# Attention 0: the first head pair's q and k projected straight into operand rows, the other projections between its maxima tiles

## The chip, the cores and the metric

The kernel runs on one core of a Trainium2 chip, in one launch. The metric is the device time of an execution in microseconds. Engines are TensorE (PE, matmuls), VectorE (DVE), ScalarE (ACT), GpSimd (POOL), and SyncE (SP), which here only issues DMAs. Every engine works through its own list of instructions in order; semaphores tie the lists together.

## What is computed

Four blocks follow each other on a tensor x of 1024 x 256 in float32: attention with 16 heads (attention 0), a mixture of experts, causal attention, and a second mixture of experts. The change lies in attention 0 only:

```python
def lora_linear(x, W, b, Bm, Am):
    out = jnp.einsum('bld,od->blo', x, W) + b
    upd = jnp.einsum('blr,or->blo', jnp.einsum('bld,rd->blr', x, Bm), Am)
    return out + SCALING * upd
q = _split(lora_linear(x, Wq, bq, Bq, Aq))     # 16 heads of 16, 1024 rows
k = _split(lora_linear(x, Wk, bk, Bk, Ak))
v = _split(lora_linear(x, Wv, bv, Bv, Av))
scores = jnp.einsum('bhqd,bhkd->bhqk', q, k) * SCALE
attn = jax.nn.softmax(scores, axis=-1)
out = jnp.einsum('bhqk,bhkd->bhqd', attn, v)
...
x = x + _layernorm(L0_attn(_layernorm(x)))
x = x + _layernorm(L0_ffn(_layernorm(x)))
x = x + _layernorm(L1_attn(_layernorm(x)))
x = x + _layernorm(L1_ffn(_layernorm(x)))
```

## The kernel before

**Precision.** A float32 operand is split into a high part in the matmul's own format (F32R) and a low part, the rest. A product is three matmuls for each of the two chunks of 128 features (high x high, low x high, high x low), six in all (`product`, L555 in the trace).

**Operand rows.** For the scores each head takes 64 partitions: for each of its 16 features three rows (slots) with a high or low part, and a fourth. In q the fourth rows of some features hold the negative maximum of the query's scores, in k they hold ones at those places. With them in place one matmul gives score minus maximum. A head pair is two heads, 128 partitions, one 1024-column slice of `q0_t` and of `k0_t`; there are 8 pairs (`PAIRS`). A unit is a pair and one half (512) of the queries; 16 units.

**Start and weights.** SP loads the adapters, x, and the raw weights, and then some constants. TensorE forms the adapters' product (L277), VectorE the effective weights `weff` (`weights_eff`, L486), ScalarE and VectorE their high and low parts (`weights_hi` L492, `weights_lo` L497), in the order k, q, v, o (`WORDER`). Norm `pre0` gives `xn`, its transpose is split into `xhi` and `xlo` (L406, L417).

**Projections (`Project0`).** Eight units of q and k (`units0`: which of q and k, which 128 outputs, which half of the rows; the four of k first) run one after another on TensorE, with PSUM banks 4 to 7 in turn; ScalarE takes the high part (L645), VectorE the low part (L652), into `parts0`. Then come the eight tiles of v (L661 adds the bias). The `parts0` have a feature per partition, not the row layout above, so SP stores them into the scratch tensors `scr_q` and `scr_k` in DRAM (`store_rows`, L575), and GpSimd loads them back as rows (`load_rows`, L581). `items0` is the list of these round trips, in the order of need: k (all 1024 columns), then q (first half) of pair 0, of pair 1, of pairs 2 and 3, 4 and 5, 6 and 7; then q's second half. `LOAD0_AT` says ahead of which unit GpSimd issues which load: six ahead of the loop. Four pairs of semaphores go round, so item n is stored after item n - 4 has been loaded. `between(14, 4, ...)` is a block of 14 matmuls (L294) whose result nobody reads, between the projections and attention.

**Attention (`attention`).** `ring` is a list of PSUM jobs in order of due time, banks 0 to 3 in two slots. A job is a maxima tile (`scores`, L800: 128 queries x 512 keys of two heads, VectorE takes the maximum in L924), a `rows` job (L812) or an output transpose. After a unit's eight maxima tiles VectorE forms `nmd` (L930), GpSimd splits it (`split_max`, L750 and L752), TensorE transposes it, ScalarE evacuates it (L880), and GpSimd places it in the fourth rows by a DMA (`place_max`, L758), and then issues the loads due at that unit. The steps themselves are `scores_t` (L831: 128 keys x 512 queries of two heads), ScalarE's exponential (L890), and `pv` (L849), two steps later. Unit 0's eight tiles and its rows job stand ahead of everything; then unit 1's first five tiles, then scoresT of step 0, and so on. A tile of a slot waits for the maximum of the tile two before it.

## Time and profile before

| | us |
|---|---|
| median of 3 runs | 924.19 (923.71 to 926.01) |
| the profiled execution | 920.87 |
| its span (first to last instruction) | 918.7 |
| TensorE busy | 853.9 (93% of the span) |
| VectorE busy | 585.5 (64%) |
| ScalarE busy | 466.2 (51%) |
| GpSimd busy | 358.4 (39%) |
| mean granted clock of TensorE | 0.959 |

Times in the rows below count from the span's start. The chain of waits is the work that ended last, followed back from the end: at each step to what released it. In a timeline the bracket gives the idle time of the engine just before, and who ended it; an entry "x8" merges eight instructions in a row. The clock in the windows view is the share of full speed that TensorE was granted: 1.00 is 2.4 GHz, 0.50 is 1.2 GHz.

### The profile page before, as it was taken

Reading aid. Unit: us, or ns where it says so; the run is one execution under the profiler, and the core shown is the slowest. Engines: PE = TensorE matmul, PEld = TensorE weight load, DVE = VectorE, ACT = ScalarE, POOL = GpSimd, SP = SyncE. Lnnn points to the kernel's source line nnn. Section 1 sums busy time; section 2 is a strip of 40 time slices with the busy share of each in tenths; the row PEclk is TensorE's granted clock in tenths of the full one; section 3 lists DMA queues with packets and bytes.
Section 4 is the critical chain, followed back from the end, with each engine's and each line's share of the span. In section 5 each row is a group of like instructions: output and inputs, shape, how many; then the busy total and the mean of one; then the engine's idle time right before and its main releaser. Section 6 shows DMA issues by size and latency. Waiting matters only on the chain.

```text
span 918.7 us, 14116 instructions
## 1 busy us (share of the span) xinstructions
PE 853.9 (93%) x5196; PEld 558.0 (61%) x5196; DVE 585.5 (64%) x892; ACT 466.2 (51%) x905; POOL 358.4 (39%) x448
## 2 busy tenths in 40 slices
PE   7879999999879999998899999898999999999994
PEld 5623333333668677776644443377788888888883
DVE  5689999994376777765567777355644544544444
ACT  4137888888465646632046676744433333333423
POOL 3221114420115445334245455330336555655632
PEclk9859999999999999998869999997999999999998
DMA  8877720100002000000983000000111011010001
...
DMA packets 22184, 49.02 MB, mean 53 GB/s; under 512 B 5252, under 2 KB 9540, under 8 KB 20836
## 3 DMA queue, kind: packets, MB, share of 16 engines
...
## 4 chain that ended last, share of the span: by engine, by line
PE 67%; DVE 15%; ACT 6%; issue 5%; DMA 4%; POOL 2%; SPq 1%; ACTq 0%; DVEq 0%; POOLq 0%
PE PS L555 37%; PE PS L849 10%; PE PS L831 9%; DVE mx L924 6%; PE PS L800 5%; ACT pt L890 3%; DVE stats L333 2%; DMA q_t<-scr_q 1%; DVE f_g L1341 1%; PE PS L805 1%; PE PS L819 1%; ACT g_hi L1249 1%; DMA wraw<-in_w_attn 1%; PE PS L812 1%; DVE x_res L389 1%
## 5 line engine op out<-in xcount | busy, mean ns | idle before, releaser
L924 DVE TENSOR_REDUCE mx<-PS 128x2 f32<-128x1024 f32 (+1 forms) x224 | 246.6, 1109 | 38.1 <-PE PS L800 17.3
L890 ACT ACTIVATE pt<-PS 128x512 f32<-128x512 f32 x448 | 222.9, 550 | 88.5 <-PE PS L831 88.5
L1836 DVE TENSOR_TENSOR m_glo<-m_g,m_ghi 128x512 fp32r<-128x512 f32 x64 | 82.6, 1290 | 127.6 <-ACT m_ghi L1816 127.6
L849 PE MATMUL PS<-pt,vaug 128*32 128x256 f32 (+1 forms) x1664 | 140.2, 387 | 1.9 <-ACT o_t L899 0.9
L1852 POOL TENSOR_TENSOR m_sw<-m_s,wb 128x512 f32<-128x512 f32 x64 | 82.7, 1292 | 138.2 <-ACT m_s L1682 112.3
L1682 ACT ACTIVATE m_s<-PS 128x512 f32<-128x512 f32 x64 | 38.3, 598 | 166.4 <-PE PS L555 166.4
L831 PE MATMUL PS<-q_t,k_t 64*128 64x512 f32 x448 | 108.8, 481 | 7.7 <-ACT pt L890 6.2
L800 PE MATMUL PS<-k_t,q_t 64*128 64x512 f32 (+1 forms) x448 | 97.5, 432 | 9.1 <-DVE mx L924 7.1
L831 PEld LDWEIGHTS PS<-q_t,k_t 64*128 64x128 f32 x448 | 43.1, 187 | 102.0 <-ACT pt L890 83.9
L555 PE MATMUL PS<-xhi,w_hi 128*128 128x512 f32 x256 | 100.9, 394 | 0.0
L555 PE MATMUL PS<-xhi,w_lo 128*128 128x512 f32 x256 | 100.6, 393 | 0.0
L555 PE MATMUL PS<-xlo,w_hi 128*128 128x512 f32 x256 | 100.6, 393 | 0.0
L849 PEld LDWEIGHTS PS<-pt,vaug 128*32 128x32 f32 x1664 | 35.8, 108 | 59.2 <-ACT pt L890 37.8
L1610 POOL TENSOR_TENSOR w_lo<-stage,w_hi 128x1024 fp32r<-128x1024 f32 x24 | 61.8, 2573 | 3.6 <-ACT w_hi L1603 3.1
L1384 POOL TENSOR_TENSOR f_sw<-f_s,wb 128x512 f32<-128x512 f32 x24 | 32.1, 1338 | 75.3 <-ACT wb L1222 43.8
L800 PEld LDWEIGHTS PS<-k_t,q_t 64*128 64x128 f32 x448 | 46.1, 201 | 25.0 <-DVE mx L924 16.6
L555 PEld LDWEIGHTS PS<-xhi,w_hi 128*128 128x128 f32 x256 | 48.8, 190 | 10.4 <-DVE m_g L1832 0.4
L555 PEld LDWEIGHTS PS<-xhi,w_lo 128*128 128x128 f32 x256 | 48.7, 190 | 10.2
L555 PEld LDWEIGHTS PS<-xlo,w_hi 128*128 128x128 f32 x256 | 48.6, 190 | 10.3
L758 POOL DMA_DIRECT2D q_t<-nmt x32 | 19.5, 610 | 86.6 <-ACT nmt L880 86.4
L555 PE MATMUL PS<-m_ghi,w_hi 128*128 128x512 f32 x128 | 50.1, 391 | 0.2 <-DVE m_glo L1836 0.2
L555 PE MATMUL PS<-m_glo,w_hi 128*128 128x512 f32 x128 | 49.8, 389 | 0.0
...
## 6 DMA issues: line engine op xcount, KB each, us to landing
...
k_t<-scr_k POOLq DMA_DIRECT2D x8, 256.0 KB, 4.3
scr_k<-parts SPq DMA_DIRECT2D x8, 256.0 KB, 3.8
q_t<-scr_q POOLq DMA_DIRECT2D x8, 256.0 KB, 7.7
...
```

Source lines behind the costliest of these rows:

```text
L555: m = pe.matmul(ps, w(c), x(c), start=start and k == 0, stop=stop and k == n - 1)
L758: pool.dma_start(q_t[SLOTS:SLOTS + 97:32, p, HALF * qh:HALF * qh + HALF], nmt[:, v % 2, :])\
L800: m = pe.matmul(PS[:, 2 * (n % 2) + par, 0:w], q_t[rows, p, HALF * qh + P * qt:HALF * qh + P * qt + P], k_t[rows, keys_of(p), HALF * kh:HA ...
L831: m = pe.matmul(PS[:, 4 + (2 * s + par) % 3, q0:HALF], k_t[rows, keys_of(p), P * kt:P * kt + P], q_t[rows, p, HALF * qh + q0:HALF * qh + H ...
L849: m = pe.matmul(PS[32 * j:32 * j + 32, 7, lo - 256 * half:256], vaug[:, kt, w:w + 32], pt[:, s % 4, par, lo:hi], start=kt == 0, stop=s + 1 ...
L890: act.activation(pt[:, s % 4, par, q0:HALF], PS[:, 4 + (2 * s + par) % 3, q0:HALF], ACT.Exp, scale=0.25).then_inc(s_e, 1)
L924: dve.tensor_reduce(mx[:, u % 4, qt:qt + 5:4, kh], PS[:, 2 * (n % 2):2 * (n % 2) + 2, 0:w], AX.X, ALU.max).then_inc(s_max, 1)
L1384: pool.tensor_tensor(f_sw[:, j % 2, :], f_s[:, j % 2, :], wb0[:, q % 2, n - 2, :], ALU.mult)\
L1610: pool.tensor_tensor(w1[e % 2][1][:, piece, :], raw1[e % 2][:, c], w1[e % 2][0][:, piece, :].bitcast(F32), ALU.subtract).then_inc(s_w1l, 1)
L1682: act.activation(m_s[:, k % 3, :], PS[:, 4 + k % 2, :], ACT.Silu).then_inc(s_f1s, 1)
L1836: dve.tensor_tensor(m_glo[:, k % 3, :], m_g[:, k % 2, :], m_ghi[:, k % 3, :].bitcast(F32), ALU.subtract)\
L1852: pool.tensor_tensor(m_sw[:, k % 3, :], m_s[:, k % 3, :], wb1[:, e, HALF * (r // I1):HALF * (r // I1) + HALF], ALU.mult).then_inc(s_f1p, 1)
```

## The change

Pair 0 no longer goes through DRAM for k and for the first half of q. `pair_hi` and `pair_lo` write, for k and q, a weight tensor of 128 columns whose columns are already in the order of the operand rows (each feature's weights three times, the fourth column zero; `wr_hi`, `wr_lo`, zeroed by GpSimd at the start). `straight_product` then gives k's first half, q's first half, and k's second half in row layout in PSUM. ScalarE writes `low_rows`, the high part in the low slots and zero elsewhere (by a scale and a bias per partition from the new table `rep0`), and VectorE writes PSUM plus bias minus `low_rows` straight into `k0_t` and `q0_t`.

The first straight and unit products stand ahead of attention; the other seven unit products, with VectorE's low parts, and the eight value products now stand inside attention: `Head0` is called after each ring job. The filling matmuls are gone, and `v_ready` is waited for only ahead of step 0. `bank_free` makes a product wait until the last job in its PSUM bank has been read. `items0` loses its pair 0 entries and cuts q's second half into four; `LOAD0_AT` moves loads behind place_max.

```diff
+            sp.dma_start(rep0[:], a["rep0"]).then_inc(s_rep, 16)
...
+            pool.memset(wr_hi[:].bitcast(F32), 0.0).then_inc(s_cst_b, 1)
+            pool.memset(wr_lo[:].bitcast(F32), 0.0).then_inc(s_cst_b, 1)
...
+    def pair_rows(m):
+        return weff[:, m, :, :].rearrange("p c (r x) -> p (c r) x", r=2)[:, :, 0:HD].unsqueeze(3).broadcast_to([P, 2 * NC, HD, SLOTS])
+    def pair_weights(w, m):
+        return w[:, m, :, :].rearrange("p c (r d s) -> p (c r) d s", r=2, s=SLOTS + 1)[:, :, :, 0:SLOTS]
+    def pair_hi(act, n):
...
+        act.activation(pair_weights(wr_hi, m), pair_rows(m), ACT.Copy).then_inc(s_wrh, 1)
+    def pair_lo(dve, n):
...
+        dve.tensor_tensor(pair_weights(wr_lo, m), pair_rows(m), pair_weights(wr_hi, m).bitcast(F32), ALU.subtract)\
+            .then_inc(s_wrl, 1)
...
+    straight0 = [(1, 0), (0, 0), (1, 1)]
+    jobs0 = [("straight", n) for n in range(len(straight0))] + [("unit", n) for n in range(len(units0))] \
+        + [("value", n) for n in range(NT)]
+    def job_bank(j):
+        return 4 + j % 2 if j < 4 else 4 + (j - 2) % 4
+    VALUES_FIRST = 3
+    def straight_product(pe, n):
+        op, hf = straight0[n]
+        pe.wait_ge(s_wrl, 2 - op)
+        pe.wait_ge(pre0.features.lo, pre0.features.base + 2 * hf + 2)
+        bank_free(pe, jobs0.index(("straight", n)))
...
+    def unit_product(pe, n):
+        op, m, hf = units0[n]
+        pe.wait_ge(s_wlo, 2 - op)
+        pe.wait_ge(pre0.features.lo, pre0.features.base + 2 * hf + 2)
+        bank_free(pe, jobs0.index(("unit", n)))
...
+    def unit_low(dve, n):
...
+        dve.scalar_tensor_tensor(parts0[2 * op + m][:, 1, h], PS[:, bank_of("unit", n), :], bqk[:, op, m:m + 1],
+                                 parts0[2 * op + m][:, 0, h].bitcast(F32), ALU.add, ALU.subtract).then_inc(s_qk0l, 1)
+        if n in (3, 5):
+            weights_lo(dve, 2 + (n - 3) // 2)
...
+    class Head0:
+        def tensor(pe, n):
+            if n < len(units0) - 1:
+                unit_product(pe, n + 1)
+            elif n == len(units0) - 1:
+                for t in range(VALUES_FIRST):
+                    value_product(pe, t)
+            elif n == len(units0):
+                for t in range(VALUES_FIRST, NT):
+                    value_product(pe, t)
+        def vector(dve, n):
+            if n < len(units0) - 1:
+                unit_low(dve, n + 1)
+            elif n == len(units0) - 1:
+                for t in range(NT):
+                    value_add(dve, t)
...
-            weights_lo(dve, 0)
-            weights_lo(dve, 1)
+            pair_lo(dve, 0)
+            pair_lo(dve, 1)
             pre0.split_one(dve, 0)
             pre0.split_one(dve, 1)
-            weights_eff(dve, (2, 3))
+            weights_lo(dve, 0)
...
-    groups0 = [(0, 1), (1, 2), (2, 4), (4, 6), (6, 8)]
-    items0 = [(op, p0, p1, 0, 2 - (op == 0)) for p0, p1 in groups0 for op in (1, 0)] + [(0, 0, 4, 1, 2), (0, 4, 8, 1, 2)]
+    groups0 = [(1, 2), (2, 4), (4, 6), (6, 8)]
+    items0 = [(op, p0, p1, 0, 2 - (op == 0)) for p0, p1 in groups0 for op in (1, 0)] + [(0, p, p + 2, 1, 2) for p in range(0, PAIRS, 2)]
-    LOAD0_AT = {-1: (0, 1, 2, 3, 4, 5), 1: (6, 7), 3: (8, 9), 4: (10,), 5: (11,)}
+    LOAD0_AT = {-1: (0,), 0: (1, 2, 3), 1: (4, 5), 2: (6, 7), 4: (8,), 5: (9, 10), 6: (11,)}
...
         def scalar(act):
+            act.wait_ge(s_rep, 16)
+            for n, (op, hf) in enumerate(straight0):
+                act.wait_ge(s_pairp, n + 1)
...
+                act.activation(low_rows[:, n % 2, :], PS[:, bank_of("straight", n), :], ACT.Identity,
+                               bias=rep0[:, 2, op:op + 1], scale=rep0[:, 0, op:op + 1]).then_inc(s_pairh, 1)
+                if n == 0:
+                    weights_hi(act, 1)
+            weights_hi(act, 2)
+            weights_hi(act, 3)
...
         def vector(dve):
+            for n, (op, hf) in enumerate(straight0):
+                dve.wait_ge(s_pairh, n + 1)
+                dve.scalar_tensor_tensor((q0_t, k0_t)[op][:, 0, HALF * hf:HALF * hf + HALF], PS[:, bank_of("straight", n), :],
+                                         rep0[:, 1, op:op + 1], low_rows[:, n % 2, :].bitcast(F32), ALU.add, ALU.subtract)\
+                   .then_inc(s_pair, 1)
+                if n == 0:
+                    weights_lo(dve, 1)
+                if n == 1:
+                    weights_eff(dve, (2, 3))
+            unit_low(dve, 0)
...
-    stages.append(between(14, 4, free_after_project0))
```

Three places show the moved work. First TensorE, where attention begins. In the kernel before, the last value product, the filling matmuls (`sel`), and maxima tiles (`k_t,q_t`):

```order
L294 MATMUL PS<-sel 128x512 [waits qk0_lo,consts_ready]
L294 MATMUL PS<-sel 128x512 x13
L800 MATMUL PS<-k_t,q_t 128x512 [waits qk0_in0,qk0_in1,v0_ready,consts_ready]
L800 MATMUL PS<-k_t,q_t 128x512 x3
L800 MATMUL PS<-k_t,q_t 128x512 [waits att0_tile_max]
L800 MATMUL PS<-k_t,q_t 128x512
```

In the changed kernel the last matmuls of unit 0, a maxima tile (two matmuls), the six of unit 1, a tile, and unit 2:

```order
L584 MATMUL PS<-xhi,wqkv_lo 128x512
L584 MATMUL PS<-xlo,wqkv_hi 128x512
L907 MATMUL PS<-k_t,q_t 128x512 [waits first_pair_ready]
L907 MATMUL PS<-k_t,q_t 128x512
L584 MATMUL PS<-xhi,wqkv_hi 128x512 [waits w_eff,features_lo,w_eff_lo]
L584 MATMUL PS<-xhi,wqkv_lo 128x512
L584 MATMUL PS<-xlo,wqkv_hi 128x512
L584 MATMUL PS<-xhi,wqkv_hi 128x512
L584 MATMUL PS<-xhi,wqkv_lo 128x512
L584 MATMUL PS<-xlo,wqkv_hi 128x512
L907 MATMUL PS<-k_t,q_t 128x512 x2
L584 MATMUL PS<-xhi,wqkv_hi 128x512 [waits w_eff,features_lo,w_eff_lo]
```

The tiles have moved ahead of the units, one product behind each; the value products now follow the eighth tile.

Second VectorE at the same place, before: the last low parts (`parts`), the value additions, the tile maxima (`mx`):

```order
L652 SCALAR_TENSOR_TENSOR parts_0_57<-PS,bqk,parts_0_57 128x512 [waits qk0_hi]
L652 SCALAR_TENSOR_TENSOR parts_1_58<-PS,bqk,parts_1_58 128x512 [waits qk0_hi]
L661 TENSOR_TENSOR vaug<-PS,bv_b 128x16x16 [waits v0_product,consts_ready]
L661 TENSOR_TENSOR vaug<-PS,bv_b 128x16x16 [waits v0_product] x7
L924 TENSOR_REDUCE mx<-PS 128x2 [waits att0_scores] x8
L930 TENSOR_REDUCE nmd<-mx 128x8 [waits att0_tile_max]
```

And in the changed kernel, from k's second half of pair 0 on:

```order
L771 SCALAR_TENSOR_TENSOR k_t<-PS,rep_86,low_rows 128x512 [waits first_pair_hi]
L693 SCALAR_TENSOR_TENSOR parts_2_59<-PS,bqk,parts_2_59 128x512 [waits qk0_hi]
L1035 TENSOR_REDUCE mx<-PS 128x2 [waits att0_scores]
L693 SCALAR_TENSOR_TENSOR parts_3_60<-PS,bqk,parts_3_60 128x512 [waits qk0_hi]
L1035 TENSOR_REDUCE mx<-PS 128x2 [waits att0_scores]
L693 SCALAR_TENSOR_TENSOR parts_2_59<-PS,bqk,parts_2_59 128x512 [waits qk0_hi]
L1035 TENSOR_REDUCE mx<-PS 128x2 [waits att0_scores]
L693 SCALAR_TENSOR_TENSOR parts_3_60<-PS,bqk,parts_3_60 128x512 [waits qk0_hi]
L504 TENSOR_TENSOR wqkv_lo<-weff,wqkv_hi 128x512 [waits w_eff_hi]
L1035 TENSOR_REDUCE mx<-PS 128x2 [waits att0_scores]
```

A low part now stands between each two tile maxima, and twice a weight split.

Third GpSimd's queue. Before, from the first load of q rows on (`scr_q`; the k load of pair 0 stands ahead of it):

```order
L581 DMA q_t<-scr_q 64x512 [waits qk0_stored1]
L581 DMA q_t<-scr_q 64x512
L581 DMA k_t<-scr_k 64x1024 [waits qk0_stored2]
L581 DMA k_t<-scr_k 64x1024
L581 DMA q_t<-scr_q 64x512 [waits qk0_stored3]
```

In the changed kernel, from its first load of rows (k of pair 1) on:

```order
L610 DMA k_t<-scr_k 64x1024 [waits qk0_stored0,scratch_pads_stored,consts_ready]
L610 DMA k_t<-scr_k 64x1024
L857 CAST nmp<-nmd 128x2x4 [waits att0_unit_max]
L859 TENSOR_TENSOR nmp<-nmd,nmp 128x2x4 [waits att0_max_split]
L865 DMA q_t<-nmt 4x4x128 [waits att0_max_evacuated]
L610 DMA q_t<-scr_q 64x512 [waits qk0_stored1,first_pair_ready]
L610 DMA q_t<-scr_q 64x512
L610 DMA k_t<-scr_k 64x2x1024 [waits qk0_stored2]
L610 DMA k_t<-scr_k 64x2x1024
L610 DMA q_t<-scr_q 64x2x512 [waits qk0_stored3]
```

Of the six pairs of loads that stood ahead of the first `nmp` one is left; q of pair 1 stands behind the maxima's DMA (`nmt`).

## Rows read from the trace of the kernel before

**Rows 1.** Busy time by engine in 90 to 190 us; columns as in the profile's windows view

```profile
core 0: us, PE busy (x) PEld busy (x) DVE busy (x) ACT busy (x) POOL busy (x), PEclk, DMA share, GB/s
90.00:190.00 100.00, 98.49 (x901) 36.41 (x893) 92.96 (x100) 81.20 (x164) 30.40 (x53) 1.00 0.30 65
```

**Rows 2.** Chain of waits, 0 to 60 us: start us, us, what

```profile
27.32 4.09 DMA scr_k<-parts
...
33.83 6.03 DMA q_t<-scr_q
...
51.54 5.23 DMA q_t<-nmt
```

**Rows 3.** Timeline of TensorE: start us, us, operation, count, idle before and releaser

```profile
16.99 0.77 PE L555 MATMUL PS<-xhi,wqkv_hi 128*128 128x512 f32 x1 [0.52 <-DVE xlo L417]
...
20.51 0.40 PE L555 MATMUL PS<-xlo,wqkv_hi 128*128 128x512 f32 x1
...
29.59 0.28 PE L555 MATMUL PS<-wqkv_hi,xhi 128*128 128x256 f32 x1
...
35.34 3.35 PE L294 MATMUL PS<-sel 96*128 96x512 f32 x14
40.00 0.72 PE L800 MATMUL PS<-k_t,q_t 64*128 64x512 f32 x4 [1.30 <-DMA q_t<-scr_q]
...
42.94 0.79 PE L800 MATMUL PS<-k_t,q_t 64*128 64x512 f32 x2 [0.34 <-DVE mx L924]
...
56.81 0.79 PE L831 MATMUL PS<-q_t,k_t 64*128 64x512 f32 x2 [0.77 <-DMA q_t<-nmt]
...
58.30 0.79 PE L831 MATMUL PS<-q_t,k_t 64*128 64x512 f32 x2 [0.27 <-ACT pt L890]
```

**Rows 4.** Timeline of VectorE, 0 to 80 us

```profile
14.36 1.28 DVE L497 TENSOR_TENSOR wqkv_lo<-weff,wqkv_hi 128x512 fp32r<-128x512 f32 x2
...
25.07 0.75 DVE L652 SCALAR_TENSOR_TENSOR parts<-PS,bqk,parts 128x512 fp32r<-128x512 f32 x1 [0.61 <-ACT parts L645]
25.74 0.68 DVE L497 TENSOR_TENSOR wqkv_lo<-weff,wqkv_hi 128x512 fp32r<-128x512 f32 x1
...
40.53 9.14 DVE L924 TENSOR_REDUCE mx<-PS 128x2 f32<-128x1024 f32 x8 [4.56 <-PE PS L800]
49.71 0.17 DVE L930 TENSOR_REDUCE nmd<-mx 128x8 f32<-128x16 f32 x1
51.71 5.75 DVE L924 TENSOR_REDUCE mx<-PS 128x2 f32<-128x1024 f32 x5 [1.83 <-PE PS L800]
...
61.05 1.23 DVE L924 TENSOR_REDUCE mx<-PS 128x2 f32<-128x1024 f32 x1 [0.26 <-PE PS L800]
62.31 0.17 DVE L930 TENSOR_REDUCE nmd<-mx 128x8 f32<-128x16 f32 x1
...
65.79 7.00 DVE L924 TENSOR_REDUCE mx<-PS 128x2 f32<-128x1024 f32 x6 [0.63 <-PE PS L800]
```

**Rows 5.** Timeline of ScalarE, one evacuation of a product

```profile
21.63 0.69 ACT L645 ACTIVATE parts<-PS,bqk 128x512 fp32r<-128x512 f32 x1 [0.94 <-PE PS L555]
```

**Rows 6.** Timeline of GpSimd's DMA issues, 40 to 52 us

```profile
40.87 1.03 POOL L581 DMA_DIRECT2D q_t<-scr_q  x2 [2.25 <-DMA scr_q<-parts]
...
51.54 0.63 POOL L758 DMA_DIRECT2D q_t<-nmt  x1 [1.11 <-ACT nmt L880]
```

**Rows 7.** Timeline of SP, stores of q rows of one pair

```profile
28.62 2.55 SPq L575 DMA_DIRECT2D scr_q<-parts  x4
```

**Rows 8.** DMA issues in 33.2-36, 40-44, 47-51: count, KB each, us to landing

```profile
q_t<-scr_q POOLq DMA_DIRECT2D x2, 128.0 KB, 5.9
...
q_t<-scr_q POOLq DMA_DIRECT2D x2, 128.0 KB, 4.3
...
q_t<-scr_q POOLq DMA_DIRECT2D x2, 256.0 KB, 8.2
```

**Rows 9.** Busy time, then granted TensorE clock (last but two), in two stretches

```profile
62.00:64.00 2.00, 2.00 (x13) 0.59 (x5) 1.64 (x4) 0.49 (x1) 0.38 (x2) 0.50 0.00 0
64.00:66.00 2.00, 2.00 (x21) 0.73 (x20) 1.37 (x2) 1.11 (x4) 0.97 (x2) 0.80 0.00 0
```

More of the change, by code:

```diff
@@ new lines, in bank_of @@
+    def bank_of(kind, n):
+        return job_bank(jobs0.index((kind, n)))
+    VALUES_FIRST = 3
[4 more added lines that the diff above has]
+        bank_free(pe, jobs0.index(("straight", n)))
+        h = slice(HALF * hf, HALF * hf + HALF)
+        product(pe, PS[:, bank_of("straight", n), :], lambda c: wr_hi[:, op, c, :], lambda c: wr_lo[:, op, c, :],
+                lambda c: xhi[:, c, h], lambda c: xlo[:, c, h], NC).then_inc(s_pairp, 1)
@@ L1916, in host @@
     d["bqk"] = np.stack([f(A + "b" + m).reshape(NC, P).T for m in "qk"], axis=1)
+    rows = np.zeros((2, P, 3), np.float32)
+    for op, (m, low) in enumerate((("q", 1), ("k", 2))):
+        for p in range(P):
+            r, c, slot = p // ROW, p % ROW // (SLOTS + 1), p % (SLOTS + 1)
+            bias = f(A + "b" + m)[P * r + c] if slot < SLOTS else np.float32(op == 1 and c % (HD // 2) == 0)
+            rows[op, p] = (1, bias, bias) if slot == low else (0, bias, 0)
+    d["rep0"] = rows.transpose(1, 2, 0)
     d["bvo"] = np.stack([f(A + "bv"), f(A + "bo")])
```

130 lines of the change are left out of this document (78 added, 52 removed).

## The prediction, made before the changed kernel ran

> **What bounds the kernel now.** I read four views of the profile, in this order. The sum over a long stretch inside attention 0, from 90 to 190 us, shows TensorE busy 98.5 of 100 us [rows 1]: from there on TensorE is the bound, and nothing of the change lies behind it but some stores and loads. So a gain made ahead of it is carried to the end as a plain shift, if nothing there becomes late. The chain of waits of the first 60 us shows what sets that shift [rows 2]: after the products a round trip through DRAM (scr_k stored, 4.09 us; k and q rows loaded, 6.03 us for the last load), then the eight maxima tiles of the first head pair, then a DMA of 5.23 us that places the maxima, then the first step. TensorE's timeline [rows 3] says how much of this the change can move: the first product starts at 16.99, the first maxima tile only at 40.00 (after 14 filling matmuls and a wait for q_t<-scr_q), the first scoresT at 56.81 after a wait for the maxima. VectorE's timeline [rows 4] gives the two dates by which I measure the shift: unit 0's maxima end at 49.88 (49.71 + 0.17), unit 1's at 62.48 (62.31 + 0.17). After that unit 2 is bound by VectorE's eight tiles, with the same pattern in both kernels. What moves 62.48 moves the end.
>
> **Start of the new chain.** The bias table is one more DMA issue ahead of x and the weights on SP, about 0.5 us, and shifts xn by as much. The two weight splits ahead of xlo shrink from 512 to 192 elements a partition. The 512 ones took 1.28 for two [rows 4]; I estimate 0.3 each. That saves 0.6: the first product starts at 17.0 as before, the added DMA and the smaller split cancel. The zero fills of wr_hi and wr_lo (512 elements each) run on GpSimd while it waits for VectorE's first moments: free; in its way they would cost below 1 us each.
>
> **The three straight products.** Eight matmuls took 3.5 us from 16.99 to 20.51, 0.44 apart; the next forty took 9.1, 0.23 apart [rows 3]. So the first product, of six, takes 2.9 with its tail, a warm one 1.5. ScalarE's evacuation takes 0.69 [rows 5], VectorE's 0.75 [rows 4]. First k product 17.0 to 19.9, ScalarE to 20.7, VectorE to 21.45. The q product ends at 21.6, ScalarE 22.3, VectorE 23.1. The third product (k, second half) shares a bank with the first and waits for 21.45: it ends at 23.0, ScalarE 23.85. VectorE stands in between with two weff (1.2, as the pair of splits, [rows 4]) until 24.3, so k's second half is ready at 25.05 and the first maxima tile runs on TensorE at 25.1 instead of 40.00. The bound is now the order on VectorE. It does unit_low(0) first: ScalarE must have done two weight casts and that unit's high part (25.75), so unit_low(0) ends at 26.5, and the first tile maximum starts there instead of at 40.53.
>
> **The interleave.** Between tile maxima VectorE now has seven unit_low and two weights_lo. A tile maximum takes 9.14 / 8 = 1.14 back to back; a unit_low 0.68, the spacing of 25.07 and 25.74; a weights_lo 0.68 [rows 4]. So 9.1 + 9 x 0.68 + 0.17 for nmd, and 0.1 for the first wait: 15.5 us, and unit 0's maxima end at 42.0 instead of 49.88. TensorE needs per tile six matmuls of 0.23 and two of at most 0.25, 1.9, against VectorE's 1.82, and may run two tiles ahead: they are about level, and I take VectorE's sum. Gain so far: 7.9 us.
>
> **What takes it back.** Unit 1's tiles need q of pair 1. Before, GpSimd issued that load at 40.87 [rows 6], ahead of all maxima. Now it stands behind place_max(0). From the end of nmd to place_max were 1.66 us (49.88 to 51.54), its issue is 0.63, and two loads are issued in 1.03 [rows 6]: the second starts 2.8 us after nmd, at 44.8. Its store is in time: SP can start it when unit 5 is split (36.4), the four stores are issued in 2.55 [rows 7] and land within 4.1 [rows 2], so at 43.1. The load itself has rows at both ends: 5.9 us for two such loads with a k load right ahead in the same queue, 4.3 for two with stores beside them, 8.2 for twice the size behind more [rows 8]. Here k of pair 1 was issued 5 us earlier, but SP's stores go on and a 1 MB k load follows 1 us behind; I take 5.0, between 4.3 and 5.9: q lands at 49.8, TensorE needs 0.5 to 0.8 to the first maximum, VectorE starts unit 1 at 50.5. Before, it started at 51.71 [rows 4]. Of 7.9 us won, 1.2 are left. The eight value products, moved here too, took 5.75 us from 29.59 to 35.34 [rows 3], 0.72 each; five of them and VectorE's additions fit into the hole of 8.5 us between 42.0 and 50.5 and cost nothing; were the load instant, they would cost up to 3.6.
>
> **Unit 1.** Before, it took from 51.71 to 62.48, 10.8 us, as the first scoresT waited for the maxima's DMA until 56.81 and the last three tiles stood behind it, spaced as the scoresT are, 1.49 apart (56.81 to 58.30) instead of 1.14 [rows 3, 4]. Now that DMA, issued at 43.7, has landed by 49 even at 5.23 us, and scoresT(0) follows tile 12 directly: 4.1 us after the unit's start (the third maximum, 3.4, and tile 12's own matmuls), against 5.1 before. The last tile's maximum starts 4.24 after scoresT(0) as before (61.05 - 56.81), so the unit takes 4.1 + 4.24 + 1.23 + 0.2 = 9.8. Another 1.0. **Sum:** unit 1's maxima end at 50.5 + 9.8 = 60.3 instead of 62.48, 2.2 us earlier. q of pairs 2 and 3 must be there at 58.8: its stores' issue ends near 44.7, they land by 49, and at 8.2 us [rows 8] it lands at 57.7, with 1.1 to spare. The removed 14 matmuls (3.35 us, [rows 3]) lay in a wait and give nothing. The further stores (q's second half in four pieces, not two) lie beside attention.
>
> **The clock, weighed.** Ahead of the first tile TensorE idled 1.30 us, then did two matmuls per 1.13 us (0.79 and 0.34 idle); its granted clock was 0.50 (1.2 GHz) still in 62 to 64, and came back in 64 to 66, after TensorE had worked without a gap [rows 3, 9]. The new kernel has an idle hole of about 4 us right before the same sparse tiles, so I give it the same low clock there. The Trainium skill, page TensorE: Matmul & The Clock Gate, section "HAM oscillation — how this bites in real kernels", says that a wait for a DMA between batches of matmuls throttles the engine, so that the next batch starts slow. The trace agrees with its 0.50 behind the gap at 40; by that rule the new hole brings the low clock too, and a gain above 2.2 us by the clock, rival (a) below, falls away.
>
> **Result.** The profiled execution took 920.87 us with a span of 918.7, 3.3 below the median of 924.19. The sum gives a span of 916.5; the same 2.2 off the median is 922.0. A measurement of this kernel can tell about 0.3%, 2.8 us, from no change, so my likeliest case counts as "same". With the load at 4.3 the gain is 2.9, with 5.9 it is 1.3.
>
> **Rivals.** (a) Faster than that. The q load lands in 4.3 us, and the clock stays at 2.4 GHz through the hole or returns before unit 1's last tiles. Then the spacing of 1.49 becomes 1.14 to 1.24 (0.6 for two), and the stalls of the next two tiles vanish (they need 2.3 us and took 62.48 to 65.79: 1.0, [rows 4]): 2.2 + 0.7 + 0.6 + 1.0 = 4.5, so 919.7. For it: TensorE is busy nearly all the time from 17 to 46; against: the hole. Chance 0.30. The Trainium skill, page DMA: Bandwidth & Descriptors, section "Anatomy of one DMA — SWDGE (gpsimd) path", gives about 2.0 us fixed and the rest by bandwidth for a DMA alone; by that, as an estimate, 256 KB would land in 2.6 us and the sum would be 4.6. The rows of such loads, 4.3 and 5.9, stand against it. (b) Slower. The interleave runs with TensorE at 1.2 GHz spacing, as the first 3.5 us of products do [rows 3], because the straight products leave short gaps (near 21.5, 23.1 and 24.7). Six matmuls of 0.44 and a tile of 0.6 are 3.2 us a step instead of 1.83, 1.4 more per tile. The 2.2 us are gone after less than two such tiles; from four on the kernel is slower by over 0.3%, and with all eight it is 11 - 2.2 = 8.8 slower, 933. Against it: the same products came to 0.23 spacing at 20.51 and kept it. Chance 0.12. (c) The q load of pair 1, or of pairs 2 and 3, is late, as the 8.2 us row says: 3.2 us more, 1.0 slower than before, 925.2, still "same". Chance 0.10.
>
> **Numbers.** Forecast 0.48, of which I count 0.05 beyond 2.8 us; (a) 0.30, (b) 0.12, (c) 0.10. Faster 0.35, same 0.53, slower 0.12. Predicted 922.0. The range 919.2 to 926.0 holds the forecast with its bounds of 4.3 and 5.9 us, most of (a), and (c), and leaves most of (b) out.
>
> **What would show it.** First tile maximum on VectorE near 26.5, and nmd of unit 0 near 42.0: past 46, it is (b). TensorE and VectorE idle for q_t<-scr_q for 4 us or more, ending near 49.8: before 48.5, it is (a). Unit 1's nmd at 60.3. A granted clock of 1.00 from 24 to 44 and of 0.50 around 52. From 90 us on, each unit's nmd 2.2 us earlier than before, at the same distance. I am wrong altogether if units 2 to 7 wait for q or k rows, or if that distance changes.

## The result and the profile after

| | before | changed kernel |
|---|---|---|
| first comparison, median of 20 and 20 runs | 922.79 us (918.37 to 930.05) | 917.69 us (913.81 to 922.22) |
| ratio | | 0.995 (95%: 0.9929 to 0.9971) |
| second comparison, 17 and 12 further runs | 920.03 us | 918.80 us |
| ratio | | 0.9971 (0.9946 to 0.9996) |
| profiled execution of the first, its span | 920.87, 918.7 us | 913.81, 912.1 us |

The kernel is faster, by 0.5% in the one comparison and by 0.3% in the other; neither interval reaches 1. The prediction, 922.0 with a range from 919.2 to 926.0, lies above both medians, and both medians lie below its range. Of the 4.3 us by which the first one misses it, 1.4 are the reference (the kernel before itself came to 922.79, not 924.19) and 2.9 are the gain: 5.1 us where 2.2 were forecast. In the second comparison the gain was 1.2 us between the medians but 2.7 between the means (921.19 and 918.45), so a median of such a spread is itself uncertain by a microsecond or more. Over all runs of the two kernels in this document, 80 of the one before (more than half of them taken beside e4 to e9) and 32 of the changed one, the means are 921.3 and 918.1 us, 3.2 apart: taken together, the gain is nearer to the 2.2 of the forecast than to 5.1. The experiments have to explain both the wrong size and the spread.

TensorE is still the bound in the steady part, as in [rows 1]. The windows view of the kernel after, then its chain of waits, where a store and a load of q rows stand, as a store and a load do in [rows 2], but of pairs 2 and 3:

```profile
90.00:190.00 100.00, 98.73 (x901) 36.47 (x899) 93.17 (x101) 81.46 (x164) 33.96 (x57) 1.00 0.20 50
```

```profile
45.49 3.27 DMA scr_q<-parts
...
49.61 7.76 DMA q_t<-scr_q
```

TensorE's timeline after, against [rows 3]:

```profile
16.54 0.77 PE L584 MATMUL PS<-xhi,wr_hi 128*128 128x512 f32 x1
...
20.35 0.40 PE L584 MATMUL PS<-xhi,wr_hi 128*128 128x512 f32 x1
...
24.71 0.49 PE L907 MATMUL PS<-k_t,q_t 64*128 64x512 f32 x2 [0.15 <-DVE k_t L771]
...
26.74 0.50 PE L907 MATMUL PS<-k_t,q_t 64*128 64x512 f32 x2
...
48.50 0.73 PE L907 MATMUL PS<-k_t,q_t 64*128 64x512 f32 x4 [1.87 <-issue]
...
53.17 0.63 PE L938 MATMUL PS<-q_t,k_t 64*128 64x512 f32 x2
...
57.46 0.79 PE L907 MATMUL PS<-k_t,q_t 64*128 64x512 f32 x2 [0.26 <-DMA q_t<-scr_q]
```

The first tile ran at 24.71 instead of 40.00, a tile and a product took 2.03 us together (24.71 to 26.74), and unit 1 began at 48.50. VectorE's timeline after, against [rows 4], with ScalarE's new evacuation in a fence of its own:

```profile
26.20 1.22 DVE L1035 TENSOR_REDUCE mx<-PS 128x2 f32<-128x1024 f32 x1
27.57 0.75 DVE L693 SCALAR_TENSOR_TENSOR parts<-PS,bqk,parts 128x512 fp32r<-128x512 f32 x1 [0.16 <-ACT parts L764]
...
41.91 0.17 DVE L1041 TENSOR_REDUCE nmd<-mx 128x8 f32<-128x16 f32 x1
...
46.66 0.42 DVE L702 TENSOR_TENSOR vaug<-PS,bv_b 128x256 f32<-128x256 f32 x1 [0.29 <-PE PS L584]
49.03 8.02 DVE L1035 TENSOR_REDUCE mx<-PS 128x2 f32<-128x1024 f32 x7 [1.95 <-PE PS L907]
...
58.50 0.17 DVE L1041 TENSOR_REDUCE nmd<-mx 128x8 f32<-128x16 f32 x1
58.59 1.22 DVE L1035 TENSOR_REDUCE mx<-PS 128x2 f32<-128x1024 f32 x1
60.46 1.23 DVE L1035 TENSOR_REDUCE mx<-PS 128x2 f32<-128x1024 f32 x1 [0.66 <-PE PS L907]
```

```profile
19.54 0.78 ACT L754 ACTIVATE low_rows<-PS,rep 128x512 fp32r<-128x512 f32 x1 [2.18 <-PE PS L584]
```

Unit 0's maxima end at 42.08 (41.91 + 0.17), unit 1's at 58.67; before, at 49.88 and 62.48. GpSimd's timeline after, against [rows 6], and the landing time of the load at 44.28, against [rows 8]:

```profile
38.19 1.30 POOL L610 DMA_DIRECT2D k_t<-scr_k  x2 [18.52 <-DMA scr_k<-parts]
...
43.63 0.65 POOL L865 DMA_DIRECT2D q_t<-nmt  x1 [1.01 <-ACT nmt L991]
44.28 1.06 POOL L610 DMA_DIRECT2D q_t<-scr_q  x2
...
49.04 1.17 POOL L610 DMA_DIRECT2D q_t<-scr_q  x2 [2.00 <-DMA scr_q<-parts]
```

```profile
q_t<-scr_q POOLq DMA_DIRECT2D x2, 128.0 KB, 3.5
```

The load that sets unit 1's start landed in 3.5 us, not in 5.0 (the median of its two DMAs; the later one, issued at 44.81, took 3.6). The clock (last but two), against [rows 9]:

```profile
48.00:50.00 2.00, 0.73 (x4) 0.33 (x4) 0.97 (x1) 0.00 (x0) 0.96 (x2) 1.00 0.92 239
50.00:52.00 2.00, 1.06 (x4) 0.47 (x4) 2.00 (x3) 0.00 (x0) 0.21 (x1) 0.71 1.04 346
52.00:60.00 8.00, 7.14 (x30) 2.88 (x28) 7.58 (x8) 3.25 (x6) 0.39 (x2) 0.50 1.11 296
60.00:62.00 2.00, 2.00 (x15) 0.66 (x13) 1.23 (x1) 1.22 (x3) 0.45 (x1) 0.73 0.90 197
62.00:64.00 2.00, 1.91 (x17) 0.65 (x15) 1.71 (x2) 1.74 (x4) 2.00 (x5) 1.00 0.35 56
```

**Where the 6.6 us between the two spans lie.** Attention 0's last maxima come 3.75 us earlier (216.71 and 212.96). A further 2.85 come later, in code that is the same in both kernels. I read the ends of five stretches in the trace of every kernel: attention 0's last nmd, the last step of the norm behind the first experts (413.76 before), of the norm behind the causal attention (two instructions, 611.85 and 614.73), and the end of the span. In us:

| kernel | unit 0 ends | unit 1 ends | unit 2 ends | attention 0, last nmd | norm to norm | 2nd norm to end | span |
|---|---|---|---|---|---|---|---|
| before | 49.88 | 62.48 | 73.00 | 216.71 | 198.09 | 303.97 | 918.7 |
| changed | 42.08 | 58.67 | 69.47 | 212.96 | 196.93 | 302.12 | 912.1 |
| e0 (changed, again) | 42.09 | 58.61 | 71.01 | 214.51 | 200.41 | 303.76 | 918.7 |
| e1 | 43.05 | 60.25 | 71.08 | 214.53 | 196.95 | 302.06 | 913.6 |
| e2 | 41.26 | 61.35 | 72.70 | 216.14 | 200.25 | 303.08 | 919.5 |
| e3 | 42.73 | 59.11 | 69.71 | 213.22 | 199.69 | 302.05 | 916.1 |
| e4 | 50.58 | 62.04 | 72.81 | 216.26 | 199.65 | 302.11 | 919.1 |
| e7 | 42.45 | 58.25 | 72.34 | 215.83 | 199.67 | 302.05 | 918.8 |
| e5 | 43.20 | 56.85 | 69.36 | 212.82 | 209.68 | 301.99 | 924.5 |
| e6 | 43.32 | 57.61 | 67.66 | 211.10 | 206.73 | 302.10 | 919.9 |
| e8 | 43.04 | 57.32 | 67.37 | 210.86 | 196.93 | 302.06 | 909.9 |
| e9 | 42.41 | 59.16 | 71.86 | 215.37 | 196.94 | 302.02 | 915.6 |

The stretch from norm to norm holds the causal attention; apart from e8 and e9 no kernel differs there from the one before, and it took from 196.93 to 209.68 us. That column is why a single span says little about this change, and why the columns left of it are the ones to compare. Over the repeated runs, too, the time goes with the mean granted clock: the fastest run of the changed kernel's first comparison (913.81 us) had 0.971 and the slowest (922.22) 0.959; of the kernel before, 917.77 us had 0.966 and 930.05 had 0.948. The start scatters too: the first product began between 16.54 and 17.12 us over all these traces.

### The profile page after: what moved, and what is told of

Same layout as the page of the kernel before. It is cut to its first block, busy times and chain, and to the rows that moved or that the text cites. A ratio compares the mean times of both kernels' runs of the same rounds, so it can differ in the third digit from the quotient of the medians.

```text
span 912.1 us, 14145 instructions
## 1 busy us (share of the span) xinstructions
PE 851.1 (93%) x5200; PEld 553.9 (61%) x5200; DVE 587.4 (64%) x897; ACT 469.0 (51%) x910; POOL 360.7 (40%) x450
## 4 chain that ended last, share of the span: by engine, by line
PE 67%; DVE 14%; ACT 6%; issue 4%; DMA 4%; POOL 2%; SPq 2%; ACTq 0%; DVEq 0%; POOLq 0%
PE PS L584 37%; PE PS L956 10%; PE PS L938 9%; PE PS L907 5%; DVE mx L1035 4%; ACT pt L1001 2%; DMA q_t<-scr_q 2%; DVE stats L340 2%; SPq L604 1%; DVE f_g L1454 1%; PE PS L926 1%; DMA scr_q<-parts 1%; PE PS L912 1%; ACT g_hi L1362 1%; DMA wraw<-in_w_attn 1%
## 5 line engine op out<-in xcount | busy, mean ns | idle before, releaser
L584 PE MATMUL PS<-m_ghi,w_hi 128*128 128x512 f32 x128 | 50.1, 391 | 0.2 <-DVE m_glo L1949 0.2
L584 PE MATMUL PS<-m_glo,w_hi 128*128 128x512 f32 x128 | 49.8, 389 | 0.0
```

The source lines that it names most:

```text
L584: m = pe.matmul(ps, w(c), x(c), start=start and k == 0, stop=stop and k == n - 1)
```

## The experiments

The first five kernels below and e5 tell apart what set unit 1's start; e3, e6, e8 and e9 ask what the clock costs. e1, e2, e3, e4 and e7 ran once each, so they are compared by the milestones of the table and not by their time. "Unit 0's end to unit 1's first maximum" is called the hole.

**e0, the changed kernel once more**, no edit.

> The changed kernel once more, beside the kernel before on the same chip. Theory: the change itself is a shift of 3.8 us, complete at the end of unit 1's maxima (58.67 against 62.48 us); the further 2.8 us by which the two profiled spans differ are scatter of the part behind it. Then unit 0's maxima end again at 42.1 and unit 1's at 58.7, within 0.3, while the length from there to the end of the span differs from the 853.4 us of the first profile by a microsecond or more. Rival: the change also shortens the later part; then that length comes out at 853.4 again within 0.5.

918.80 us against 920.03. From unit 1's end to the end of the span it took 860.1 us, not 853.4, as the theory of scatter wants. The hole was 6.88 us (42.09 to 48.97), the changed kernel's first trace had 6.95: the early part repeats to a tenth up to unit 1's end. Unit 2 does not: 12.40 us instead of 10.80. Its first tile waited 0.76 us for q of pairs 2 and 3 (TensorE's timeline of e0; the changed kernel's first trace has 0.26), and the clock came back in 64 to 66, not in 60 to 62 (windows view of e0, second fence):

```profile
57.90 0.79 PE L907 MATMUL PS<-k_t,q_t 64*128 64x512 f32 x2 [0.76 <-DMA q_t<-scr_q]
```

```profile
62.00:64.00 2.00, 2.00 (x16) 0.70 (x12) 0.75 (x2) 1.00 (x2) 2.00 (x4) 0.50 0.17 30
64.00:66.00 2.00, 2.00 (x20) 0.84 (x16) 1.54 (x2) 1.17 (x3) 0.97 (x2) 0.92 1.12 250
```

So attention 0's part of the gain was 2.2 us here (216.71 - 214.51) and 3.75 in the first trace. The causal attention then took 2.3 of it back (200.41 - 198.09), and the span was that of before.

**e1, pair 1's q load ahead of the maxima's split.**

```diff
-    LOAD0_AT = {-1: (0,), 0: (1, 2, 3), 1: (4, 5), 2: (6, 7), 4: (8,), 5: (9, 10), 6: (11,)}
+    LOAD0_AT = {-1: (0, 1), 0: (2, 3), 1: (4, 5), 2: (6, 7), 4: (8,), 5: (9, 10), 6: (11,)}
...
-        if v == 0:
+        if v == -1:
             pool.wait_ge(s_pair, len(straight0))
```

> The load of pair 1's q rows is issued ahead of the loop instead of behind place_max(0). Theory: its store has landed by about 43.6, so the load goes out 0.7 us earlier, and place_max, now behind it, has slack (its rows are needed at 53): unit 1's maxima end at 58.0 instead of 58.7. Rival: GpSimd, now waiting for the store, holds place_max back and step 0 becomes late: unit 1 ends at 58.7 or later.

The hole grew to 7.85 us (43.05 to 50.90), and unit 1 ended at 60.25, not at the 58.0 of the theory; the rival had the date right, but not the way. GpSimd had to wait for the store, and the split of the maxima stood behind that wait; TensorE's rows job waited for the split, and five value products stood behind the rows job. They ran partly at 1.2 GHz (0.21 us apart instead of 0.12). GpSimd, then TensorE, then VectorE, each from e1's timeline:

```profile
43.38 1.03 POOL L610 DMA_DIRECT2D q_t<-scr_q  x2 [2.96 <-DMA scr_q<-parts]
44.45 0.19 POOL L857 CAST nmp<-nmd 128x8 fp32r<-128x8 f32 x1
```

```profile
45.07 0.27 PE L919 MATMUL PS<-ident,nmp 128*16 128x128 f32 x1 [2.43 <-POOL nmp L859]
...
50.36 0.73 PE L907 MATMUL PS<-k_t,q_t 64*128 64x512 f32 x4
```

```profile
50.47 0.42 DVE L702 TENSOR_TENSOR vaug<-PS,bv_b 128x256 f32<-128x256 f32 x1 [0.29 <-PE PS L584]
50.90 9.14 DVE L1035 TENSOR_REDUCE mx<-PS 128x2 f32<-128x1024 f32 x8
```

What follows: the cover of the value products, which the prediction costed at nothing, ends only 1.4 us ahead of unit 1's first tile in the changed kernel (last vaug 47.08, TensorE on at 48.50). Here it was gone, and the products became the bound themselves.

**e7, the same with all eight value products ahead of the rows job.** (Run after e1; it separates the load from the products.)

```diff
-    VALUES_FIRST = 3
+    VALUES_FIRST = 8
```

> As e1_q_load_ahead, and all eight value products stand ahead of the rows job on TensorE. Theory: in e1 the gain was lost because the rows job, late by GpSimd's wait for the store, held five value products behind it on TensorE, and unit 1's first tile stood behind those. With the values ahead, unit 1's first maximum starts 5.6 us after the end of unit 0's (6.95 in the changed kernel, 7.8 in e1), and unit 1's maxima end 15.2 us after it (16.6 and 17.2). Rival: the q load itself landed later in e1; then the distance stays at 7 or more.

The hole shrank to 6.16 us (42.45 to 48.61), 0.8 less than in the changed kernel, though not to the 5.6 of the theory. Half of the 0.8 is only that unit 0 ended 0.37 later; unit 1 began 0.42 earlier, and the load had been issued 0.37 earlier (the later of its two DMAs at 44.44 instead of 44.81). TensorE went on at 48.08, 3.6 us behind that issue, as in the changed kernel (3.7): the load was indeed the last to come there. But 0.4 us is all that this order gives, and it was lost at once, because q of pairs 2 and 3 did not come earlier. TensorE's timeline of e7:

```profile
59.85 0.79 PE L907 MATMUL PS<-k_t,q_t 64*128 64x512 f32 x2 [3.08 <-DMA q_t<-scr_q]
```

Unit 2 ended at 72.34, 2.9 later than in the changed kernel. Rival (c)'s second half, q of pairs 2 and 3 late, is real once the first is out of the way. The two DMAs of its load, the first issued at 48.77, took 9.5 us in the median and 10.4 the later one, against the median of 8.2 of [rows 8].

**e2, k of pair 1 loaded right ahead of its q, in the same queue.**

```diff
-    LOAD0_AT = {-1: (0,), 0: (1, 2, 3), 1: (4, 5), 2: (6, 7), 4: (8,), 5: (9, 10), 6: (11,)}
+    LOAD0_AT = {0: (0, 1, 2, 3), 1: (4, 5), 2: (6, 7), 4: (8,), 5: (9, 10), 6: (11,)}
```

> The k load of pair 1 (two DMAs of 256 KB) moves behind place_max(0) as well, right ahead of the q load in GpSimd's queue. Theory: what made such a q load take 5.9 us in the kernel before is the k load right ahead of it, and 3.7 us is what it takes without: the second q load goes out at 46.1 and lands 5.9 later at 52.0, unit 1's maxima end at 62.4. Rival: the other traffic set the 5.9, not the order in the queue: it lands 3.7 to 4.3 later, unit 1 ends at 60.0 to 60.6.

The hole was 10.46 us (41.26 to 51.72) instead of 6.95, 3.5 more. The issue of the k load takes 1.1 us of GpSimd. The rest is the landing, in the DMA view of e2 for loads issued from 42 to 45 (the first fence: the first q load) and from 42 to 46 (the second: the mean of both, so about 5.6 for the later one):

```profile
q_t<-scr_q POOLq DMA_DIRECT2D x1, 128.0 KB, 4.4
```

```profile
k_t<-scr_k POOLq DMA_DIRECT2D x2, 256.0 KB, 4.3
...
q_t<-scr_q POOLq DMA_DIRECT2D x2, 128.0 KB, 5.0
```

The later q load was issued at 45.25, and TensorE went on at 50.88: 5.6 us, where the theory had 5.9 and the rival 3.7 to 4.3. In the changed kernel it was issued at 44.81, and TensorE went on at 48.50: 3.7. The k load right ahead in the queue thus costs the q load's landing about 2 us, 3 with its own issue; the remaining 0.5 lies in place_max (0.2) and in the first maximum (0.3). The load of 5.9 in [rows 8] had a k load right ahead as well. The other traces agree. In the five where the k load of pair 1 had landed before the later q DMA was issued (the changed kernel, e0, e3, e7, e9), that DMA took 3.3 to 3.8 us; in the six where the k load was still under way (e1, e2, e4, e5, e6, e8), 4.6 to 5.6. SP's stores ran beside it in the changed kernel too, so they alone don't make the long ones.

**e4, the straight rows alone, without the interleave.** All unit and value products, VectorE's low parts and additions stand ahead of attention again; there are no filling matmuls.

```diff
-            unit_product(pe, 0)
+            for n in range(len(units0)):
+                unit_product(pe, n)
+            for n in range(NT):
+                value_product(pe, n)
...
-            unit_low(dve, 0)
+            for n in range(len(units0)):
+                unit_low(dve, n)
+            for n in range(NT):
+                value_add(dve, n)
...
-    att0 = attention("att0", False, q0_t, k0_t, operands0, loads0, lambda pe: pe.wait_ge(s_vaug0, NT), split_f0, 9, 5, 3, 2, Head0)
+    att0 = attention("att0", False, q0_t, k0_t, operands0, loads0, lambda pe: pe.wait_ge(s_vaug0, NT), split_f0, 9, 5, 3, 2)
```

(LOAD0_AT issues items 0 to 3 ahead of the loop.)

> The straight products of pair 0 stay, but all unit and value products, low parts and value additions stand ahead of the first maxima tile again, and the loads of pairs 1 to 3 ahead of the loop. Theory: the straight rows alone free nothing, since TensorE has 7 x 1.4 + 5.8 us of products to do from 24.3, so that the first tile's maximum starts at 40.4 as in the kernel before (40.53), unit 0's maxima end at 49.7 and unit 1's at 61.5 to 62.4: the gain comes from the interleave. Rival: the gain comes from the shorter way of pair 0; then unit 0's maxima end several us before 49.88.

Unit 0 ended at 50.58 and unit 1 at 62.04, within 0.7 of before, as the theory wants. VectorE's eight tiles began at 41.23 instead of 40.53: the round trip is gone, and three straight products, with all the other products and additions ahead of the tiles, fill its time. The gain of the change is the interleave; the straight rows are what makes it possible.

**e3, 21 filling matmuls in the hole and behind unit 1's tiles**, results not read.

```diff
+            if n == len(units0):
+                pe.wait_ge(sems["att0_tile_max"], 8)
+                fill(pe, 8, 3)
+            if n == 9:
+                pe.wait_ge(s_vaug0, NT)
+            if 9 <= n <= 13:
+                fill(pe, 2, 7)
+            elif 14 <= n <= 16:
+                fill(pe, 1, 7)
```

> TensorE is given 21 matmuls whose results nobody reads: 8 in the wait for pair 1's q rows, two behind each of unit 1's first five maxima tiles, one behind each of the next three. Theory (rival (a) of the prediction, the clock term): the granted clock stays at 1.00 from 48 to 62, scoresT and tiles come 1.24 apart instead of 1.49, unit 1's maxima end at 58.2 (0.5 earlier) and unit 2's at 68.0 (1.4 earlier than 69.47). Rival: the low clock costs nothing there, as VectorE sets the pace, and the fillers only stand in the way: both dates unchanged or up to 1 us later.

The clock stayed at 1.00 through the hole and the unit (windows view of e3):

```profile
52.00:60.00 8.00, 7.08 (x37) 2.87 (x35) 7.62 (x8) 3.26 (x6) 0.39 (x2) 1.00 1.12 294
```

Yet from unit 0's end to unit 1's the kernel took 16.38 us, against 16.59, and unit 2 took 10.60 against 10.80, as the rival has it. At 1.2 GHz unit 1 is bound by VectorE all the same (seven maxima in 8.02 us in the changed kernel, hardly an idle gap), so the clock is worth 0.4 us here where it returns at 61. It is worth more where it returns at 64: in e0 VectorE stood idle 0.94, 1.25 and 0.46 us between unit 2's first tiles, in e3 once for 0.60 behind 0.35 at its start, and unit 2 took 12.40 against 10.60.

**e5, the unit products earlier, so that the round trips start earlier.** TensorE does two products behind each of the first two tiles, and the last in the fifth; the values are cut finer, and the q load goes ahead as in e1.

```diff
+    UNITS_AT = {0: (1, 2), 1: (3, 4), 2: (5,), 3: (6,), 4: (7,)}
+    VALUES_AT = {5: (0,), 6: (1,), 7: (2, 3), 8: (4, 5, 6, 7)}
...
-        if n in (3, 5):
-            weights_lo(dve, 2 + (n - 3) // 2)
+        if n in (6, 7):
+            weights_lo(dve, n - 4)
```

> On top of the load ahead of the loop, the unit products come two per tile behind the first two tiles, then one each behind the next three, and the value products are spread behind tiles 5 to 7 with four behind the rows job. Theory: what bounds unit 1 is the round trip that begins when unit 5 is split; that happens at 34.5 instead of 36.5, its store lands before unit 0's maxima end, so GpSimd waits for nothing, and the load is back at 46. Unit 0's maxima end near 43, unit 1's first maximum starts at 46.6 instead of 49.0, unit 1's maxima end at 56.3 instead of 58.7. The time is 2 us below the changed kernel's, 0.992 of the kernel before, give or take the scatter of the later part. Rival: VectorE waits for the two products in a row and loses more at unit 0 (past 44.5) than the load gains.

919.89 us, ratio 1.0001 (0.9977 to 1.0026), where 0.992 was expected. Unit 1 ended at 56.85, 1.8 us earlier than in the changed kernel, as hoped: now VectorE's own queue sets the start, with no wait (timeline of e5):

```profile
47.07 0.42 DVE L702 TENSOR_TENSOR vaug<-PS,bv_b 128x256 f32<-128x256 f32 x1 [0.29 <-PE PS L584]
47.51 9.14 DVE L1034 TENSOR_REDUCE mx<-PS 128x2 f32<-128x1024 f32 x8
```

Unit 2 gave it back (12.51 us against 10.80): TensorE waited 0.93 us for q of pairs 2 and 3, and the clock was 0.50 in 60 to 62 and 0.81 in 62 to 64. At attention 0's end 0.14 us were left.

**e6, e5 with fillers**, two in the hole and e3's behind the tiles.

> As e5_units_early with fillers on TensorE: 2 ahead of unit 1's tiles, 2 behind each of its first five tiles, one behind each of the other three. Theory: the granted clock stays at 1.00 up to 66, and unit 2's maxima end 27.0 minus the shorter hole after unit 0's, 1.0 to 1.5 us earlier relative to unit 1's end than in a run where the clock returned late; the time is 0.5 to 1 us below e5. Rival: nothing to gain, as VectorE sets the pace: equal to e5 within 0.3 us.

914.35 us, ratio 0.9943 (0.9921 to 0.9964), with e5's 1.0001 from the same chip and the same runs of before beside it: the intervals do not meet. Here the fillers help: the granted clock was 1.00 from 46 to 68, unit 2 took 10.05 us, and attention 0's last maxima came at 211.10, 1.7 earlier than e5's and 5.6 earlier than before's. The mean granted clock of the runs was 0.972 in e6 and 0.960 in e5; the 10 us or so at 0.50 in e5's attention 0 make about 0.006 of that by my estimate (half of 10 in 920), so the clock differed later as well. The other 3.8 us between the medians of e5 and e6 no trace of mine explains: e6's profiled execution was its slowest one (921.72 us of 912.73 to 921.72), with 206.73 us from norm to norm.

**e8 and e9, fillers in the causal attention**: e8 is e6 with them, e9 the changed kernel with them. The addition, called behind each job of the ring until two steps are under way:

```diff
+                def late(pe, n, s, kind, i):
+                    count = 9 if n == 3 else 0 if kind != "scores" else 1 if s >= 0 or i % 4 < 2 else 2
+                    for _ in range(count):
+                        pe.matmul(PS[:, 7, :], sel[:, 0, :], sel[:, 0:4, :].rearrange("p e t -> p (e t)"),
+                                  start=True, stop=True)
```

> The kernel of e6_units_early_fill with one addition in the causal attention: nine matmuls whose result is not read behind its fourth maxima tile, where TensorE stood idle 2.16 us ahead of the first rows job (447 to 452 us in the trace of the changed kernel), and one or two behind each later tile until two steps are under way. Theory: the later part of the program differs from run to run, 196.93 to 209.68 us from the last step of the mixture's norm (410 to 414 us) to the next norm (607 to 620 us), because the clock falls to 0.50 at about 452 us, when TensorE has little to do, and comes back at 472 in one run and at 502 in another. A unit of maxima tiles takes 5.1 us there at 0.50, and its four maxima take VectorE 3.5. With the fillers the clock should stand at 1.00 from 450 to 480, this stretch should take 193 to 195 us, and the median should be 3 to 5 us below the 914.35 of e6_units_early_fill, at 910 to 911, with less scatter among the runs. Rival: the clock falls there in spite of the fillers, or another wait sets the stretch; it takes 197 to 207 us, and the median stays within 0.3% of 914.35.

> The changed kernel with the same fillers in the causal attention alone. Theory of the clock: 193 to 195 us for the stretch between the two norms (196.93 and 200.41 in the two profiles of the changed kernel), clock 1.00 from 450 to 480 us, and a median 3 to 5 us below the 918.80 and 917.69 of the changed kernel, 913 to 915. The difference to e8_both_fills is then what the early part costs, 3 to 5 us. Rival: stretch 197 to 207 us, median within 0.3% of 918.

e8: 913.70 us, ratio 0.9938 (0.9911 to 0.9965). e9: 917.57, ratio 0.9966 (0.9944 to 0.9988). The rival holds: the stretch from norm to norm took 196.93 and 196.94, not 193 to 195, e8's median is 0.65 below e6's (the intervals of their ratios overlap), and e9's is where the changed kernel's was. The clock did what the theory said as long as the fillers ran, and no longer. TensorE, then GpSimd, from e8's timeline, then its windows view:

```profile
445.36 2.33 PE L931 MATMUL PS<-sel 96*128 96x512 f32 x9
...
461.71 0.49 PE L919 MATMUL PS<-k_t,q_t 64*128 64x256 f32 x2 [0.51 <-DVE mx L1055]
...
463.68 0.37 PE L937 MATMUL PS<-ident,nmp 128*16 128x128 f32 x1 [1.15 <-POOL nmp L871]
```

```profile
459.72 1.24 POOL L610 DMA_DIRECT2D k_t<-scr_k  x2
460.92 1.42 POOL L610 DMA_DIRECT2D q_t<-scr_q  x2
...
463.00 0.25 POOL L869 CAST nmp<-nmd 128x8 fp32r<-128x8 f32 x1
```

```profile
460.00:464.00 4.00, 2.33 (x18) 1.04 (x17) 2.76 (x5) 1.09 (x4) 3.81 (x9) 0.73 0.75 165
464.00:468.00 4.00, 4.00 (x27) 1.52 (x26) 0.96 (x1) 1.35 (x3) 1.59 (x3) 0.50 1.55 227
```

TensorE waited twice, 0.51 and 1.15 us, behind the last filler and GpSimd's load issues. A mean of 0.73 over 460 to 464 puts a single fall near 461.8, so behind the first of these waits and ahead of the second; it was still 0.50 up to 468. The distances from the norm to the nmd of each unit show what the fillers gave and lost:

| units of the causal attention | 3rd | 4th | 5th | 6th | 7th | 8th | 9th | 16th |
|---|---|---|---|---|---|---|---|---|
| changed | 49.4 | 54.7 | 62.1 | 66.5 | 72.2 | 78.1 | 90.0 | 168.2 |
| e8 and e9 | 49.1 | 53.7 | 62.1 | 66.5 | 72.2 | 78.1 | 90.0 | 168.2 |
| e0 | 50.1 | 55.4 | 62.9 | 70.0 | 75.6 | 81.6 | 93.5 | 171.7 |
| e5 | 50.1 | 55.4 | 62.9 | 69.9 | 78.4 | 87.9 | 102.8 | 181.0 |
| e3, and e4 and e7 within 0.1 | 52.0 | 57.3 | 64.8 | 69.2 | 74.9 | 80.8 | 92.7 | 171.0 |

One microsecond was won by the fourth unit, and lost in the fifth. The scatter arises in two places. In e3, e4 and e7 it arises ahead: their first unit already came 2.3 us later than the changed kernel's (40.8 behind the norm, not 38.6), the third 2.6, and the distance then stayed. In e3 the clock was 0.50 in all of 442 to 452 us, where the changed kernel's mean was 0.84. In e0 and e5 (and in e2, and for the most part in e6) it arises behind, between the fifth and the ninth unit, where the clock returned at about 471 us in the changed kernel, at about 480 in e0, and at about 507 in e5. The windows view of the changed kernel, then of e3, the changed kernel again, and e5:

```profile
442.00:452.00 10.00, 7.70 (x39) 4.36 (x37) 5.81 (x10) 0.44 (x2) 2.38 (x5) 0.84 0.99 273
```

```profile
442.00:452.00 10.00, 9.01 (x29) 5.33 (x28) 5.42 (x7) 1.26 (x2) 2.47 (x3) 0.50 1.24 230
```

```profile
470.00:480.00 10.00, 8.91 (x77) 4.11 (x77) 6.29 (x12) 4.79 (x14) 2.75 (x8) 0.97 1.00 165
```

```profile
490.00:500.00 10.00, 10.00 (x56) 3.93 (x58) 4.05 (x8) 3.98 (x11) 4.52 (x11) 0.50 0.28 65
500.00:510.00 10.00, 10.00 (x69) 4.00 (x61) 5.83 (x8) 4.58 (x12) 3.44 (x10) 0.67 0.29 95
```

TensorE was shown busy 10 of 10 us in e5 and still at 1.2 GHz. So the places of the scatter are shown, and that the clock goes with it. What decides when the clock falls and returns is open, and fillers in that later part, from the fifth unit on, were not tried: their bank belongs to pv there.

The best ratios measured are e8's and e6's, 0.9938 and 0.9943; their intervals overlap with the changed kernel's 0.995 and 0.9971.

## Why the prediction was wrong, step by step

- **Start, straight products, first tile: right.** First product at 17.0 forecast, 16.54 to 17.12 measured over the traces; the first tile on TensorE forecast at 25.1, measured at 24.71; first maximum at 26.5, measured 26.20. ScalarE's evacuation with a scale per partition took 0.78 instead of the 0.69 of [rows 5], and changed nothing.
- **Interleave: right, with a small error.** From the first maximum to unit 0's end 15.5 us forecast, 15.88 measured, 42.0 and 42.08. TensorE took 2.03 a step, not 1.9, so it and not VectorE was the slower of the two at first (VectorE idle 0.16 ahead of its second tile). Rival (b) did not come: the matmuls were 0.23 apart from 20.35 on.
- **The q load of pair 1: this step failed, by its size.** The mechanism was as told: place_max 1.55 us behind nmd (1.66 forecast), the second load issued 2.73 behind it (2.8), TensorE and VectorE idle for it. But where the prediction wanted an idle TensorE of 4 us or more that ends near 49.8, it was idle for 1.87, to 48.50, at the very bound that the prediction had set for rival (a). The landing was put at 5.0 between bounds of 4.3 and 5.9, and took 3.5. I took my upper bound from a load with a k load right ahead of it in the queue, and e2 shows that this neighbour alone makes about 2 us. The lower bound, 4.3, was read as a load with stores beside it. It too had a k load under way in its queue: the one issued at 37.59 and 38.09 landed at 42.23, behind the issue of the later q load at 41.38. So both bounds were prices of a neighbour that the new place doesn't have; nothing here forbade less, and the bounds of the sum did not go below 4.3. Hole: 8.5 forecast, 6.95 measured, 6.88 in e0.
- **Unit 1: right.** 9.8 forecast, 9.64 measured. So unit 1 ended at 58.67 instead of 60.3, the difference being 0.08 - 1.55 - 0.16.
- **The range: too narrow for what varies.** The load's 1.6 us alone would not have taken the result out of it: 924.19 less 3.8 is 920.4. Of the 4.3 us of error the load makes 1.6 and the reference 1.4; the last 1.3 no trace ties to a cause. They are less than the scatter of the later part, for which the range had no term.
- **Unit 2, "the same pattern in both kernels": not so.** q of pairs 2 and 3 was to land at 57.7 and be needed at 58.8. It landed at 57.4 (49.61 + 7.76), as forecast, but 1.6 us of earlier work made it needed at 57.2. The error of the step before thus used up the 1.1 us to spare, and TensorE waited 0.26, in e0 0.76, in e7 3.08. That is rival (c) at its edge.
- **The clock: right that it falls, incomplete on its return.** It fell to 0.50 behind the hole, but late: it was 1.00 through the hole, the first four matmuls at 48.50 took 0.73 us, and the fall lies in 50 to 52 (0.71). In e2, where TensorE idled 5.01 us, it fell inside the hole (0.64 in 48 to 50), and the first four took 1.22. The section "HAM oscillation — how this bites in real kernels" of the Trainium skill's page TensorE: Matmul & The Clock Gate says that the batch behind a wait for a DMA starts slow. The trace of e2 agrees, with its 1.22 us; that of the changed kernel does not at the batch's start, with its 0.73. The clock returned in 60 to 62 in one trace and in 64 to 66 in the other, and unit 2 took 1.6 us more in the latter, the load's wait of 0.76 included. Rival (a) as written, a load in 4.3 us together with the clock, gave 4.5 us. What came was the load faster than (a), and the clock in neither trace as (a) wants it, since it came back behind unit 1's last tiles both times: 3.8 us at unit 1's end, 3.75 and 2.2 at the end of attention 0.
- **The plain shift to the end: right for attention 0 and the experts, not for the causal attention.** From 90 us on the shift was kept (3.53 at unit 2, 3.75 at the last unit, 3.6 at 404 us). The causal attention scatters by more than the whole change. I had read its stretch in one profile only, and one profile cannot show that it varies. I had also set the forecast against the median of 3 runs, which came out 1.4 to 4.6 above four later medians of the same kernel (922.79, 920.03, 920.36, 919.64).

The page DMA: Bandwidth & Descriptors of the Trainium skill, section "Anatomy of one DMA — SWDGE (gpsimd) path", led in the prediction to an estimate of 2.6 us for this load. The trace's 3.5 lies between that and the row of 4.3: as a lower bound the estimate would have held, as the value not.
